# A decoder block with a product-key expert layer: gather pieces, store queue, TensorE order and the form of the layer norms

**Trace summary.** The page is one execution under the profiler, slowest core; times in us unless marked ns, Lnnn a source line. Parts: engine busy times, 40 slices in busy tenths (PEclk is TensorE's granted clock), DMA queues, the critical chain, the costliest instruction groups (busy, mean ns, idle before and its releaser), DMA issues.

```text
span 426.0 us, 12817 instructions
## 1 busy us (share of the span) xinstructions
PE 344.2 (81%) x5592; PEld 288.3 (68%) x5592; DVE 288.7 (68%) x955; ACT 173.1 (41%) x328; POOL 18.8 (4%) x26
## 2 busy tenths in 40 slices
PE   4340696494899989999999899999996999971995
PEld 3230384354878767978887678788865888961795
DVE  2369645995857499899686998996869825381101
ACT  2351155392022278860152789500545771101610
POOL 7005001003000000000000000000000000000000
PEclk9775579596557999999999999999998999965999
DMA  8900100009498300369174004590830088438000
GB/s 263 342 29 0 49 2 1 2 3 385 81 158 122 79 2 27 135 266 194 35 119 106 3 2 168 240 192 3 149 76 3 2 355 157 90 71 155 3 2 25
DMA packets 76935, 43.61 MB, mean 102 GB/s; under 512 B 68944, under 2 KB 74064, under 8 KB 74576
## 3 DMA queue, kind: packets, MB, share of 16 engines
q1 hardware_dynamic: 76304, 42.79, 39.5%
q10 hardware_dynamic: 576, 0.01, 0.1%
HBM read 24.83 MB, written 1.18 MB: 61 GB/s over the span
## 4 chain that ended last, share of the span: by engine, by line
PE 67%; DVE 10%; ACT 10%; DMA 5%; issue 5%; SPq 3%; DVEq 0%; ACTq 0%
PE bank L1050 45%; PE bank L1232 8%; PE bank L1166 8%; PE bank L1213 4%; ACT Z L529 3%; SPq L344 2%; DMA xT<-xT_in 2%; PE bank L1140 2%; DVE sidx L794 1%; DMA oh_row<-a_scratch 1%; ACT AT L559 1%; ACT scr L518 1%; DMA wa<-attn_WT 1%; PE bank L1228 1%; DVE sval L789 1%
## 5 line engine op out<-in xcount | busy, mean ns | idle before, releaser
L1050 PEld LDWEIGHTS bank<-Z,oh_row 128*64 128x64 bf16 x3072 | 69.5, 130 | 20.8 <-issue 20.8
L1050 PE MATMUL bank<-Z,oh_row 128*64 128x16 bf16 x3072 | 75.1, 207 | 9.5 <-DVE oh_row L874 5.5
L529 ACT CAST Z<-bank 128x512 bf16<-128x512 f32 x96 | 50.1, 604 | 7.2 <-PE bank L1050 6.3
L1050 PE MATMUL bank<-hT,deT 128*128 128x256 f32 x128 | 36.9, 415 | 8.7 <-DVE sidx L794 8.7
L1050 PEld LDWEIGHTS bank<-hT,deT 128*128 128x128 f32 x128 | 31.8, 306 | 13.0 <-issue 11.0
L909 DVE TENSOR_TENSOR wcol<-oh_col,w 64x1536 bf16<-64x1536 bf16 x32 | 30.4, 949 | 12.8 <-PE bank L1050 12.3
L1232 PE MATMUL bank<-ue,A 128*128 128x256 f32 x160 | 38.2, 389 | 0.0
L1232 PEld LDWEIGHTS bank<-ue,A 128*128 128x128 f32 x160 | 36.7, 307 | 0.7
L1166 PE MATMUL bank<-ue,A 128*128 128x256 f32 x96 | 34.9, 462 | 0.0
L1213 PE MATMUL bank<-ident,AT 128*128 128x128 f32 x128 | 22.2, 299 | 14.1 <-ACT AT L559 9.2
L1050 PE MATMUL bank<-aa,wup 128*128 128x256 f32 x128 | 32.2, 411 | 0.5 <-DVE aa L708 0.5
(11 more groups left out here) (154 smaller groups left out, 535.3 us busy)
## 6 DMA issues: line engine op xcount, KB each, us to landing
oh_row<-a_scratch SPq DMA_DIRECT2D x16, 1024.0 KB, 7.6
ue<-up_embed SPq DMA_DIRECT2D x1, 2048.0 KB, 11.5
xT<-xT_in SPq DMA_DIRECT2D x4, 256.0 KB, 3.2
vT<-ctxT_in SPq DMA_DIRECT2D x4, 256.0 KB, 3.6
wup<-W_upT SPq DMA_DIRECT2D x1, 1024.0 KB, 7.7
deT<-down_embed_T SPq DMA_DIRECT2D x1, 1024.0 KB, 7.5
out<-AT SPq DMA_DIRECT2D x4, 256.0 KB, 2.4
wa<-attn_WT SPq DMA_DIRECT2D x1, 512.0 KB, 4.2
```

The lines of the kernel that those rows point to most:

```text
L529: nc.scalar.copy(Z3[:, part, 2 * n:2 * n + 2, :].rearrange("p b t -> p (b t)"), ps_ring[n % 4][:, :]).then_inc(s_zpart[part], 1)
L1050: return nc.tensor.matmul(out_, lhsT, rhs, start=start, stop=stop)
```

**Old kernel.**

| what | value |
|---|---|
| time, median of 3 runs | 429.79 us (429.6 to 431.17) |
| profiled execution, its own time | 428.0 us |
| its span | 426.0 us |
| TensorE matmuls busy | 344.2 us, 81% of the span |
| VectorE busy | 288.7 us, 68% |
| ScalarE busy | 173.1 us, 41% |
| GpSimd busy | 18.8 us, 4% |
| mean granted TensorE clock | 0.88 of full speed |

**Reference program.**

```python
def layernorm(x, eps=1e-05):
    m = mean(x, -1); v = var(x, -1)
    return (x - m) / sqrt(v + eps)

def attn(x):                       # a gated linear scan over time; two sequences are scanned as one of 4
    gates, values = split(x @ W.T + b)
    return scan(h = sigmoid(gates) * h + tanh(values))

def xattn(k, v):                   # WKV recurrence over time with running maxima
    ...

def ffn(x):
    h = silu(x @ W_up.T + b_up) @ W_down.T + b_down
    q = h @ W_q.T                                     # 8 heads, two halves
    sx, ix, sy, iy = top8 of q against two sets of keys
    sc, indices = top8 of the 64 sums sx + sy          # 64 experts of 2048 for each token
    z = silu((h . down_embed[indices]) * softmax(sc))
    return sum(z * up_embed[indices])

x = layernorm(x + attn(x))
x = layernorm(x + xattn(x, ctx))
x = layernorm(x + ffn(x))
```

**Change tried.**

- The variance matmul gives one column for each sequence, with tokens on the partitions. Its root and reciprocal work on a 128x2 tile instead of 128x256, and TensorE then repeats the result to all partitions (`scale`).
- `gather` runs in two pieces of 16 tokens for each quarter instead of four of 8, with two output products between pieces instead of one.
- The output stores go from SyncE's queue to ScalarE's; the last group is normed and stored by sequence, the stores of the last group staying on SyncE's queue.
- On TensorE a first `spread` comes before `sim`, `turn` comes one step later, and the attention products of the third group come before the first round, with the gates in another bank.
- In the start ScalarE's first `wkv1` precedes the second group's `attn`, and the first group's numerator moves from GpSimd to VectorE.

```diff
-        rstd = sb("rstd", [P, GT], F32)
+        rcol = sb("rcol", [P, PAR], F32)
...
+        def attn_in_round(ahead):
+            return ahead is not None and ahead > 2
+        def gates_bank(g):
+            return ps_out[1] if g == 2 else ps_ln
...
 # SyncE
             def one_round(experts, mixers, ahead):
                 turn_rows(experts, 2)
                 turn_rows(experts, 3)
-                if not first_group(experts):
-                    store(experts - 1)
...
             turn_rows(GROUPS - 1, 2)
             turn_rows(GROUPS - 1, 3)
-            store(GROUPS - 2)
-            store(GROUPS - 1)
+            for r in range(PAR):
+                store_last(GROUPS - 1, r)
...
 # GpSimd
-            wkv3(0)
             wkv3(1)
...
 # ScalarE
             def var(g, n):
                 act.wait_ge(s_var, g * 2 + n + 1)
-                nc.scalar.activation(rstd[:, :], ps_ln[:, GT:2 * GT], ACT.Sqrt, bias=eps[:, 0:1]).then_inc(s_rstd, 1)
+                nc.scalar.activation(rcol[:, :], ps_ln[:, GT:GT + PAR], ACT.Sqrt, bias=eps[:, 0:1]).then_inc(s_rstd, 1)
...
+            def store(g):
+                act.wait_ge(s_ob, g * PAR + PAR + BASE)
+                act.dma_start(out.rearrange("(g r) t d -> g t r d", r=PAR)[g], ob[:, :, :]).then_inc(s_store, 16)
...
                 for n in range(1, 4):
                     up(mixers, n)
+                if not first_group(experts):
+                    store(experts - 1)
                 down(mixers)
...
             uk_sum(0)
+            wkv1(0)
             attn(1)
-            wkv1(0)
...
             slots(0)
+            attn(2)
...
             weigh(GROUPS - 1, 0)
+            store(GROUPS - 2)
             weigh(GROUPS - 1, 1)
...
 # VectorE
             def var(g, n):
+                dve.wait_ge(s_rstd, g * 2 + n + 1)
+                nc.vector.reciprocal(rcol[:, :], rcol[:, :]).then_inc(s_rcol, 1)
+
+            def scale(g, n):
                 d = (x1, x2)[n]
-                dve.wait_ge(s_rstd, g * 2 + n + 1)
-                (first_step, mix_step)[n](g, nc.vector.reciprocal(rstd[:, :], rstd[:, :]))
                 dve.wait_ge(s_cen, g * 2 + n + 1)
-                nc.vector.tensor_tensor(d[:, :, :], d[:, :, :], rstd[:, :].unsqueeze(1).broadcast_to([P, KC, GT]),
+                dve.wait_ge(s_rrow, g * 2 + n + 1)
+                nc.vector.tensor_tensor(d[:, :, :], d[:, :, :],
+                                        ps_ln[:, GT:2 * GT].unsqueeze(1).broadcast_to([P, KC, GT]),
                                         ALU.mult).then_inc(s_ln, 1)
...
 # TensorE
             def var(g, n):
                 pe.wait_ge(s_sq, g * 2 + n + 1)
-                for k in range(KC):
-                    last = mm(ps_ln[:, GT:2 * GT], mean_w[:, :], sq[:, k, :], k == 0, k == KC - 1)
+                for r in range(PAR):
+                    for k in range(KC):
+                        last = mm(ps_ln[:, GT + r:GT + r + 1], sq[:, k, r * T:(r + 1) * T], mean_w[:, 0:1],
+                                  k == 0, k == KC - 1)
                 last.then_inc(s_var, 1)
+
+            def scale(g, n):
+                if first_group(g) and n == 0:
+                    pe.wait_ge(s_const, 2)
+                pe.wait_ge(s_rcol, g * 2 + n + 1)
+                for r in range(PAR):
+                    last = mm(ps_ln[:, GT + r * T:GT + (r + 1) * T], rcol[:, r:r + 1].broadcast_to([P, P]), ident[:, :],
+                              True, True)
+                last.then_inc(s_rrow, 1)
...
-            PIECES = 4
+            PIECES = 2
...
                 gather(experts, 3, 0)
                 var(mixers, 1)
-                outp_rest(experts - 1, 12)
+                outp_rest(experts - 1, 12, 4)
+                scale(mixers, 1)
                 gather(experts, 3, 1)
-                outp_rest(experts - 1, 13)
-                outp_rest(experts - 1, 14)
-                gather(experts, 3, 2)
-                outp_rest(experts - 1, 15)
-                gather(experts, 3, 3)
                 for j in range(4):
                     up(mixers, j)
                 down(mixers)
+                spread(experts, 0)
                 sim(mixers, 0)
                 sim(mixers, 1)
-                spread(experts, 0)
                 spread(experts, 1)
-                if ahead is not None:
+                if attn_in_round(ahead):
                     attn(ahead)
-                turn(experts, 0)
                 for n in range(2, NBANK):
                     spread(experts, n)
-                    turn(experts, n - 1)
+                    turn(experts, n - 2)
...
             slots(0)
+            attn(2)
             for g in range(GROUPS - 1):
                 one_round(g, g + 1, g + 2 if g + 2 < GROUPS else None)
```

More of the change, by code:

```diff
@@ L218, in decoder_kernel @@
         s_exp_step = sem("expert_vector_step")
+        s_last_step = sem("last_output_norm_step")
         s_out_step = sem("output_norm_step")
@@ L224, in decoder_kernel @@
         s_var = sem("variance_ready")
-        s_rstd = sem("rstd_ready")
+        s_rstd = sem("deviation_by_token_ready")
+        s_rcol = sem("rstd_by_token_ready")
+        s_rrow = sem("rstd_repeated_ready")
         s_ln = sem("ln_ready")
@@ L345, in turn_rows, with store_last @@
                                        ).then_inc(s_ohrT[n], 16)
[L347 to L350, removed]
+            def store_last(g, r):
+                sp.wait_ge(s_ob, g * PAR + r + 1 + BASE)
+                sp.dma_start(out[g * PAR + r, :, :], ob[:, r, :]).then_inc(s_store, 16)
             def one_round(experts, mixers, ahead):
@@ L413, in wkv3 @@
                 pool.wait_ge(s_ea, g + 1)
[L414 to L417, removed]
+                pool.wait_ge(s_ctx, g * 16)
                 nc.gpsimd.tensor_tensor(num, ea[:, W:2 * W], vT[:, :, :].rearrange("p k t -> p (k t)"), ALU.mult)
@@ L441, in attn @@
             def attn(g):
-                gate_ps = ps_ln[:, :].rearrange("p (s t) -> p s t", t=T)
+                gate_ps = gates_bank(g)[:, :].rearrange("p (s t) -> p s t", t=T)
                 act.wait_ge(s_params, g * 2 + 1)
@@ L452, in attn @@
                     act.wait_ge(s_y, 1 + BASE)
+                if g == 2:
+                    act.wait_ge(s_y, 4 + BASE)
                 for k in range(KC):
@@ L467, in var, with out_stats_last @@
                 act.wait_ge(s_var, g * 2 + n + 1)
-                nc.scalar.activation(rstd[:, :], ps_ln[:, GT:2 * GT], ACT.Sqrt, bias=eps[:, 0:1]).then_inc(s_rstd, 1)
+                nc.scalar.activation(rcol[:, :], ps_ln[:, GT:GT + PAR], ACT.Sqrt, bias=eps[:, 0:1]).then_inc(s_rstd, 1)
+            def out_stats_last(g, r):
+                act.wait_ge(s_vo, g * PAR + r + 1)
+                nc.scalar.activation(vo[:, r:r + 1], mv[:, r, 1:2], ACT.Sqrt, bias=eps[:, 0:1]).then_inc(s_ro, 1)
+            def store(g):
+                act.wait_ge(s_ob, g * PAR + PAR + BASE)
+                act.dma_start(out.rearrange("(g r) t d -> g t r d", r=PAR)[g], ob[:, :, :]).then_inc(s_store, 16)
             def silu_table():
@@ L596, in one_round @@
                         indices(mixers, 1)
+                turned(experts, NBANK - 2)
+                z_step(mixers, 0)
                 turned(experts, NBANK - 1)
-                z_step(mixers, 0)
                 z_step(mixers, 1)
@@ L604, in one_round @@
                     var(ahead, 0)
+                choose2(mixers)
                 z_step(mixers, 3)
-                choose2(mixers)
                 z_step(mixers, 4)
@@ L651, in _ @@
             weigh(GROUPS - 1, 0)
+            store(GROUPS - 2)
             weigh(GROUPS - 1, 1)
             spread(GROUPS - 1, 0)
-            for n in range(1, NBANK):
+            spread(GROUPS - 1, 1)
+            for n in range(2, NBANK):
+                turned(GROUPS - 1, n - 2)
                 spread(GROUPS - 1, n)
-                turned(GROUPS - 1, n - 1)
+            turned(GROUPS - 1, NBANK - 2)
             turned(GROUPS - 1, NBANK - 1)
-            out_stats(GROUPS - 1)
+            for r in range(PAR):
+                out_stats_last(GROUPS - 1, r)
         @block.vector
@@ L667, in carry_wait, with stepper @@
                 carriers[0] += 1
-            def stepper(step_sem, per_group, groups_before=0):
+            def stepper(step_sem, per_group, without=None):
                 count = [0]
@@ L676, in step @@
                     ins.then_inc(step_sem, 1)
-                    dve.wait_ge(step_sem, (g - groups_before) * per_group + count[0])
+                    turn = g - 1 if without is not None and g > without else g
+                    dve.wait_ge(step_sem, turn * per_group + count[0])
                     if before_plain:
@@ L685, in stepper @@
                 return step, restart
-            first_step, first_restart = stepper(s_first_step, 3)
-            mix_step, mix_restart = stepper(s_mix_step, 18)
+            first_step, first_restart = stepper(s_first_step, 2)
```

(78 more changed lines are left out.)

7 lines of the change are left out of this document (3 added, 4 removed).

**Predicted.** The prediction took a VectorE-bound start, rounds with TensorE nearly always busy, and a tail to set the end. Sum: 429.8 - 9 (tail) - 6.5 (start) - 5 (attention) + 1 (rounds) = 410.3 us; predicted 410.5, range 402.5 to 419.

**Effect.** The kernel now needs 1.8% more time.

| kernel | median, us | range, us | ratio to before, 95% interval |
|---|---|---|---|
| before, in the same series | 430.48 | 429.6 to 431.18 | |
| changed | 438.5 | 436.58 to 439.6 | 1.0183 (1.0139 to 1.0226) |

The change made the kernel slower by 1.8%; 410.5 us had been predicted. The profiled execution has a span of 437.6 us, where that of before had 426.0.

A forecast was written before the change was run, and what follows sets the result against it.

The forecast's parts named there:

- The norm in the rounds: Rounds: eight weight passes for single columns plus four for the repeat cost about 1 us per norm, 5 us over five.
- The rival: Each round's norm stalls TensorE, 3 us at five norms; low clock swallows the start's gain; about 432 us, slower chance 0.04.
- Larger pieces: Rounds: larger gather pieces halve the changes between gather and output products, giving about 4 us back.
- The attention moved out of the first round: Third group's attention products move into a stretch where TensorE waited 5.5 us for one-hot rows; gain 5 us.
- The tail: Last group: store no longer queues behind transposes, about 8.5 us; norming the two last sequences separately, 0.5 us.
- The start: Before the rounds: earlier update exponentials, a smaller reciprocal and the first numerator on VectorE gain net about 6.5 us.

**Why the prediction was wrong.**

What made the kernel slower is the new form of the norms: the variance by one-column matmuls, root and reciprocal on 128x2, and the repeat by TensorE. With the norm alone put back, the changed kernel took 424.78 us instead of 438.5, 1.1% faster than the kernel before; with the norm alone added, the kernel before rose from 429.4 to 449.08 us. Everything else in the change together is a gain, but a far smaller one than predicted. Without the 5 us that the prediction put down for the norm, its sum is 405.3 us; 424.78 us were measured. Of the 28.2 us between its sum (410.3 us) and the result, 19.5 us are thus gains that did not come, and 8.7 us are the norm, at 13.7 us instead of 5.

- **The norm in the rounds: the step that failed and turned a gain into a loss.** The prediction took "about 1 us more for each of five norms, 5 us", TensorE's own time, and left out the clock. TensorE's own time was about right: in the kernel before with the norm alone and the variance 128 columns wide, two dense stages grew by 2.5 us each, of which 1.65 us are a wait. There the repeat stands for a reciprocal that VectorE reaches only after the expert choice:

```profile
266.30 0.71 PE L1062 MATMUL bank<-ident,rcol 128*128 128x128 f32 x4 [1.65 <-DVE rcol L707]
```

  But the norm also makes TensorE's clock fall in the gather stages, in two ways. First, right behind the one-column variance, with TensorE never idle. In the kernel before with the norm alone and with the DMA transposes of the one-hots, which otherwise begin during the gather, held back until all gathers were done, the half level held for 13.6 us in two rounds with one column, and in neither with 128; it cost 3 us in the gather stage and over 2 in the up products of each round. Over all traces, the clock fell within 0.5 us of the end of a one-column variance in 8 of the 8 gather stages that had reached it at the full level, and behind one of 128 or 256 columns in none of 7. Among the dense products the same passes were followed by a fall in 1 case of 10, so what runs around them counts too; what it is was not tried.

  Second, behind a standstill at the edge of a block of TensorE's code that came late while the one-hot transposes ran: with the norm alone and 128 columns, the third round's gather stage took 37.3 us, and 30.6 us once the transposes were held back (one execution of each). In the kernel before, with the same transposes and the same pieces, no such standstill stood in that stage. That the norm's added instructions move the block edges against the transposes fits this, but was not tried by itself. Not every wait lets the clock fall: in the changed kernel TensorE waited 1.10 us at 170.3 and at 257.8 us among the dense products, and the full level held.
- **How it adds up in the changed kernel.** Between the two profiles, 14.0 us apart, putting the norm back took 10.9 us out of the four gather stages, 2.3 out of the dense ones, 0.5 out of the stretches from up products through spread and 1.4 out of the tail, and lost 1.0 in the start. 5.3 of the 10.9 are the last gather stage, which has no norm; there the clock was at half for 18.6 us behind a standstill of 1.18 us, where it was at half for 3.8 us with the norm back. With TensorE's order put back instead and the norm left new (431.81 us), that stage was as short, 27.1 us for 32.7, so these 5.3 us are not a norm's own work. In the last three gather stages of the changed kernel the half level held for 6.8 us right behind one-column variances and for 28.8 us behind standstills, so here the second way holds the clock down longer. After 140 us the half level held for 65 us in all, and for 45 us with the norm put back. How much of the 13.7 us each takes is not settled: with the variance 128 columns wide the changed kernel took 428.36 to 439.54 us.
- **The rival.** The prediction's way to the other side, a norm that stalls TensorE in its longer loop, to 432 us, named the right part. Its mechanism, waits of 3 us at each norm, was not the one: in the changed kernel TensorE's waits for the norm's reciprocal came to 2.2 us in all, the longest 0.64 us. A low clock it expected in the start; the clock fell in the gather stages.
- **Larger pieces, said to be worth 4 us.** In the changed kernel they gave 3.0 us (441.54 us with the small ones back), near the forecast. In the kernel before, alone, they cost 0.34% (430.49 us): new standstills at block edges, of 0.7 and 1.2 us in the second and third round, stand against what fewer changes between products gave.
- **The attention moved out of the first round, said to be worth 5 us.** It was worth nothing there: the stretch from up products through spread went from 32.4 to 33.3 us with 8 matmuls fewer. TensorE now reached the spread's later quarters ahead of VectorE, which writes their weighted one-hots only after the top-8 search. VectorE, then TensorE, of the changed kernel:

```profile
149.72 1.90 DVE L935 TENSOR_TENSOR wcol<-oh_col,w 64x1536 bf16<-64x1536 bf16 x2
...
156.56 1.90 DVE L935 TENSOR_TENSOR wcol<-oh_col,w 64x1536 bf16<-64x1536 bf16 x2
```

```profile
151.72 0.98 PE L1088 MATMUL bank<-oh_row,wcol 128*32 128x128 bf16 x48 [1.86 <-issue]
...
158.56 1.50 PE L1088 MATMUL bank<-oh_row,wcol 128*32 128x128 bf16 x48 [3.73 <-issue]
```

  Each spread starts 0.1 us after a `wcol` ends (149.72 + 1.90, 156.56 + 1.90); the profile calls the wait "issue". The attention had filled that hole, and with it empty the clock was at half from 157.4 to 164.2 us.
- **The tail, said to be worth 9 us.** The store did leave the path. The seventh spread began 14.4 us after the last gather (394.5 to 408.8) instead of 21.7 (378.8 to 400.5), 7.4 us sooner, and waited for the last transpose, as foreseen; that transpose landed 14.3 us after the last gather, where in the kernel before it had taken 11.9. Behind that wait the clock fell, and from the seventh spread to the end the kernel took 28.8 us instead of 25.5. About 4 us were left.
- **The start, said to be worth 6.5 us.** The first gather began 3.9 us sooner; with the norm back it still began 2.9 us sooner, so the smaller reciprocal, its repeat paid for, brought 1.0 us. The rest fits VectorE's 3.9 us wait for the exponentials, which is gone, but the order of the exponentials and the numerator's move were not tried one by one.
- **The dense stages, where the prediction priced nothing but the norm.** With the norm put back they still took 3.7 us more than before (71.1 us for 67.4). By the code the new order moves one `turn` into each of them, and in two of the three TensorE now waits 1.1 us for a `Z` copy of ScalarE, a wait that the kernel before did not have there.

On the code blocks, the Trainium skill, page "Runtime: NRT & Kernel Launch", section "Instruction fetch mechanics", says that code streams in blocks of 16 KiB through a DMA queue of its own and that the cost of a block's edge is "mostly hidden". The size agrees (44 blocks, 0.72 MB here). Hidden the cost was not: TensorE stood up to 1.5 us at an edge in the last three gather stages of the changed kernel, and the clock fell behind it.

**What to carry to other kernels.**

Where TensorE is kept busy by small matmuls, price an edit by the granted clock of the stage as well as by its instructions: replacing 256-column matmuls by one-column ones saved nothing here (1.13 us before, 1.05 us after), and was followed by up to 13.6 us at half clock in a stage that never stood still. Work on TensorE may be filling a wait for another engine; before moving it out of a stage, look at what the next instruction would wait for. And when a stage changes that an edit does not touch, look at the clock and at the "issue" standstills before looking for a dependency.

**What the runs showed of the hardware that was not expected.**

- The clock fell without any idle time of TensorE: busy without a break at the full level from 205.0 to 216.2 us, then the half level for 13.6 us, behind eight one-column passes of 1.05 us in all (the kernel before with the norm alone, one-hot transposes held back); the same eight passes with 128 columns took 1.16 us and the clock stayed. The Trainium skill, page "TensorE: Matmul & The Clock Gate", section "HAM oscillation — how this bites in real kernels", names waits for a DMA between bursts of matmuls as what lets the clock fall. The falls behind standstills in the changed kernel are of that kind, though the waits are shorter than in its example (1.39 us at 202.0, half level from 205.2); falls with TensorE busy throughout that section does not cover.
- Once down, the clock stayed down under full load: 17.0 us of unbroken work, mostly gather and output products, at the half level (294.2 to 311.2 us, the kernel before with the norm alone, 128 columns wide).
- Blocks of TensorE's code can come late while one-hot transposes run: 7.2 us and 400 instructions apart in the third round of the kernel before with the norm alone. With the transposes held back and 128 columns they came 4.2 to 5.5 us and at most 300 instructions apart in the same stage. It does not always happen: in the kernel before, with the same transposes, they came at most 5.6 us and 300 instructions apart there.
- Where a late block makes TensorE stand, it stands at a fixed place in the code: 58 of 58 such waits came 186 to 194 recorded instructions past a multiple of 256, and the profile gives them no cause but "issue".
